# An audio tower on one core: order of the early loads, place of the zeros, order of the steps, and signals of the experts' scatters

**Trace summary.** How to read it: one execution, slowest core, us unless ns; L and a number is a source line. 1 busy time by engine, 2 the same in 40 slices (tenths; PEclk the granted TensorE clock), 3 DMA queues, 4 the chain that set the end, 5 groups by cost and what they waited for, 6 DMA issues and landing times.

```text
span 469.5 us, 8116 instructions
## 1 busy us (share of the span) xinstructions
PE 435.5 (93%) x3284; PEld 372.6 (79%) x3284; DVE 256.7 (55%) x558; ACT 218.4 (47%) x367; POOL 95.0 (20%) x91
## 2 busy tenths in 40 slices
PE   1779997999999999999999979999999999999991
PEld 1257785887788877899979869899898998988981
DVE  3357984446764396984373552734637236355370
ACT  4358651653335333254473633735447146354460
POOL 1037951213200200014300154030120300301001
PEclk9869998999999999999999999999999999999997
DMA  8945244000000003997899999999799497740000
GB/s 257 256 139 161 57 136 118 1 0 1 1 1 1 0 2 135 404 381 286 216 407 406 391 408 360 391 400 391 278 340 373 144 364 291 258 157 19 1 1 26
DMA packets 46303, 93.41 MB, mean 199 GB/s; under 512 B 3442, under 2 KB 3588, under 8 KB 46261
## 3 DMA queue, kind: packets, MB, share of 16 engines
q1 hardware_dynamic: 42679, 84.49, 50.8%
q0 software_dynamic: 2592, 6.47, 4.0%
q10 hardware_dynamic: 990, 1.84, 1.3%
HBM read 82.57 MB, written 10.99 MB: 199 GB/s over the span
## 4 chain that ended last, share of the span: by engine, by line
PE 83%; DMA 6%; DVE 5%; SPq 2%; issue 1%; ACT 1%; POOL 0%; DVEq 0%; POOLq 0%; ACTq 0%
PE ps_s L986 33%; PE ps_p L986 25%; PE ps_t L986 22%; DMA xt<-in_x 3%; SPq L445 2%; DVE stats L723 2%; PE ps_t L1041 1%; DMA raw<-in_w_tok 1%; DMA xs_rows<-h 1%; PE ps_t L1140 1%; DVE nbias L732 1%; PE ps_p L1195 1%; DVE xT_lo L737 1%; DVE wout_lo L737 1%; DVE h L767 1%
## 5 line engine op out<-in xcount | busy, mean ns | idle before, releaser
L986 PE MATMUL ps_s<-xTe,ring 128*128 128x150 f32 x1024 | 136.2, 293 | 3.3 <-issue 2.4
L986 PEld LDWEIGHTS ps_s<-xTe,ring 128*128 128x128 f32 x1024 | 133.2, 191 | 5.8 <-issue 5.8
L737 DVE TENSOR_TENSOR wout_lo<-ring,wout_hi 128x512 fp32r<-128x512 f32 x128 | 84.2, 689 | 23.8 <-ACT wout_hi L688 23.3
L688 ACT ACTIVATE wout_hi<-ring 128x512 fp32r<-128x512 f32 x128 | 78.6, 626 | 7.9 <-PE ps_t L986 3.4
L698 ACT ACTIVATE hmT<-ps_s 128x600 f32<-128x600 f32 x32 | 21.5, 671 | 109.9 <-PE ps_s L986 109.9
L737 DVE TENSOR_TENSOR hm_lo<-hmT,hm_hi 128x512 fp32r<-128x512 f32 x32 | 22.1, 691 | 75.9 <-ACT hm_hi L692 75.9
L986 PE MATMUL ps_t<-wout_hi,hm_hi 128*128 128x512 f32 x128 | 51.7, 404 | 0.5 <-DVE wout_lo L737 0.5
L986 PE MATMUL ps_t<-wout_lo,hm_hi 128*128 128x512 f32 x128 | 50.0, 391 | 0.0
L986 PE MATMUL ps_t<-wout_hi,hm_lo 128*128 128x512 f32 x128 | 49.9, 390 | 0.0
L556 POOL DMA_INDIRECT out<-eorow,to_idx x8 | 8.1, 1015 | 155.3 <-DVE eorow L965 155.0
L986 PEld LDWEIGHTS ps_t<-wout_hi,hm_hi 128*128 128x128 f32 x128 | 24.0, 188 | 8.6 <-DVE wout_lo L737 3.4
(11 more groups left out here) (168 smaller groups left out, 721.1 us busy)
## 6 DMA issues: line engine op xcount, KB each, us to landing
ring<-in_wi SPq DMA_DIRECT2D x32, 1024.0 KB, 14.1
ring<-in_wout SPq DMA_DIRECT2D x32, 1024.0 KB, 14.4
xt<-in_x SPq DMA_DIRECT2D x8, 480.0 KB, 4.3
xs_rows<-h SPq DMA_DIRECT2D x8, 301.2 KB, 5.0
raw<-in_w_tok SPq DMA_DIRECT2D x4, 512.0 KB, 7.0
out<-h SPq DMA_DIRECT2D x8, 240.0 KB
h_rows<-h SPq DMA_DIRECT2D x8, 240.0 KB
xrow<-xs_rows ACTq DMA_DIRECT2D x6, 300.0 KB, 7.6
```

The lines of the kernel that those rows point to most:

```text
L688: nc.scalar.activation(wouts[0][:, n % WB], ring[s][:, n % 4], ACT.Copy).then_inc(wo_hi, 1)
L737: return nc.vector.tensor_tensor(lo, src, hi.bitcast(F32), ALU.subtract)
L986: return nc.tensor.matmul(o, a, b, start=first, stop=last, **kw)
```

**Starting point.**

| what | value |
|---|---|
| time, median of 3 | 470.19 us (469.18 to 472.82) |
| profiled execution: its own time, its span | 471.25 us, 469.5 us |
| busy: TensorE, its weight loads | 435.5 us (93%), 372.6 us (79%) |
| busy: VectorE, ScalarE, GpSimd | 256.7, 218.4, 95.0 us |
| mean granted clock of TensorE | 0.977 |
| granted clock, 0 to 25, 25 to 50, 50 to 75, 75 to 100 us | 0.92, 0.88, 1.00, 0.93 |
| granted clock, 100 to 225 us | 1.00 |
| TensorE busy of 25 us, in 25 to 50 and in 75 to 100 us | 23.37, 22.23 us |
| DMA share in 0 to 25, 25 to 50, 250 to 440 us | 0.85, 0.48, 0.81 |

**Task.**

```python
x = x[:, :240].reshape(64, 15, 1024)
x = layer_norm(x, g1, b1, 1e-6)
h = layer_norm(x @ W + b, g2, b2, 1e-6)              # 1024 -> 512

a = layernorm(h)                                      # linear attention, 16 heads of 32, sequences of 15
q, k, v = elu(a @ Wq.T) + 1, elu(a @ Wk.T) + 1, a @ Wv.T
kv = einsum('bhtd,bhte->bhde', k, v)
z = 1 / (einsum('bhtd,bhd->bht', q, k.sum(2)) + 1e-6)
h = h + einsum('bhtd,bhde,bht->bhte', q, kv, z).reshape(b, t, c) @ Wo.T

t = layernorm(h)                                      # 8 experts, top 1, capacity 150
logits = t @ gate.T;  top1 = argmax(logits);  probs = softmax(logits)
rank = position of the token among those of its expert, kept if rank < 150
h = h + probs[top1] * (gelu(t @ wi[top1]) @ wo[top1])  # 512 -> 2048 -> 512, 0 for dropped tokens
```

**Modification.** Four things change. SyncE issues the third tile's rows ahead of the first square weight, and the constants and the gate after the fifth tile's rows. The zeros stand in three tiles of the values' buffer (`vsb`) instead of the token buffer (`h2`), so the wait for their copies moves from the sixth tile's h_stats on VectorE to its v_copy on ScalarE. The numbers of PLAN are new, which gives each engine another order of steps (all lines of PLAN change; those of the token stage are shown). In the experts, VectorE combines the main rows as soon as their product is done and signals them alone; the rest rows follow with a signal of their own (`o_sb`), for which GpSimd waits between the two scatters and TensorE before it writes the rest's bank again.

```diff
--- before.py
+++ after.py
@@ -55,99 +55,99 @@
 PLAN = {
...
-    "bias_add": (23.23,),
+    "bias_add": (22.34,),
...
-    "embed": (17.14, 25.48, 33.96, 40.26, 46.56, 57.07, 90.95, 101.70,),
-    "embed_b": (22.69, 31.17, 37.47, 43.77, 49.79, 60.30, 93.76, 106.27,),
+    "embed": (17.14, 26.93, 33.96, 40.26, 46.56, 57.07, 90.95, 101.70,),
+    "embed_b": (22.69, 30.08, 37.47, 43.77, 49.79, 60.30, 93.76, 106.27,),
...
-    "gb": (28.99, 30.08,),
-    "gb_copy": (31.15, 31.84,),
+    "gb": (25.84, 32.87,),
+    "gb_copy": (28.13, 34.44,),
...
-    "w_hi": (23.92, 28.13, 35.05, 38.65,),
+    "w_hi": (24.86, 29.00, 38.54, 44.31,),
...
-    "wt_lo": (9.47, 10.26, 12.00, 12.79, 13.58, 14.37, 20.92, 22.13,),
+    "wt_lo": (9.57, 10.36, 12.10, 12.89, 14.40, 15.91, 18.49, 21.79,),
     "xT_hi": (
-        14.57, 15.88, 22.59, 25.91, 30.12, 34.41, 37.37, 40.93, 44.45, 47.44, 53.20, 56.66, 75.89, 83.08, 97.17,
...
+        12.51, 13.82, 23.03, 26.85, 31.28, 33.80, 37.37, 40.53, 43.67, 47.28, 53.34, 57.09, 74.55, 75.19, 97.17,
...
     "xT_lo": (
-        15.47, 20.20, 23.49, 27.58, 31.83, 35.54, 38.52, 42.36, 45.35, 48.75, 54.69, 58.69, 78.87, 83.98, 98.65,
...
+        13.68, 15.19, 23.93, 27.75, 32.18, 34.97, 38.27, 42.39, 44.90, 48.18, 54.68, 58.82, 76.19, 76.91, 98.65,
...
-    "x_rec": (8.80, 19.78, 21.71, 31.41, 38.10, 49.47, 66.42, 75.95,),
...
-    "x_stats": (4.90, 16.20, 17.99, 28.81, 33.75, 43.50, 60.84, 66.84,),
...
+    "x_rec": (8.90, 19.30, 22.60, 31.54, 40.13, 47.60, 63.28, 70.84,),
...
+    "x_stats": (5.00, 16.70, 20.00, 28.89, 36.20, 43.11, 60.68, 68.24,),
...
 }
@@ -352,8 +352,8 @@
             "r_diff", "r_exp", "meta_rdy", "r_oh", "r_ps", "idx_rdy"))
         rest_clear, token_idx, row0_ps, eo0_rdy = (sem(n) for n in ("rest_clear", "token_idx", "row0_ps", "eo0_rdy"))
         counts_rdy, rank_read = sem("counts_rdy"), sem("rank_read")
-        rowT_ps, rowT_sb, hm_ps, g_sb, hm_hi, hm_lo, y_sb = (sem(n) for n in (
-            "rowT_ps", "rowT_sb", "hm_ps", "g_sb", "hm_hi", "hm_lo", "y_sb"))
+        rowT_ps, rowT_sb, hm_ps, g_sb, hm_hi, hm_lo, y_sb, o_sb = (sem(n) for n in (
+            "rowT_ps", "rowT_sb", "hm_ps", "g_sb", "hm_hi", "hm_lo", "y_sb", "o_sb"))
         wo_hi, wo_lo, wo_used, rest_done = sem("wo_hi"), sem("wo_lo"), sem("wo_used"), sem("rest_done")
 
         block = ctx.enter_context(nc.Block())
@@ -424,12 +424,14 @@
             load_wt(3)
             sp.dma_start(xt[:, 1], x_t[1]).then_inc(x_in[1], 16)
             sp.dma_start(gb[:], g2b2b).then_inc(gb_in, 16)
-            load_w(2)
-            sp.dma_start(cst[:], consts).then_inc(c_in, 16)
-            sp.dma_start(gsb[:], gate.rearrange("(k p) e -> p k e", p=P)).then_inc(gate_in, 16)
             for t in range(2, NT):
                 sp.wait_ge(xT_ps, 2 * (t - 1))
                 sp.dma_start(xt[:, t % 2], x_t[t]).then_inc(x_in[t % 2], 16)
+                if t == 2:
+                    load_w(2)
+                elif t == 4:
+                    sp.dma_start(cst[:], consts).then_inc(c_in, 16)
+                    sp.dma_start(gsb[:], gate.rearrange("(k p) e -> p k e", p=P)).then_inc(gate_in, 16)
                 if t < 5:
                     n = t + 1
 
@@ -440,7 +442,7 @@
                         sp.wait_ge(w_lo, KC)
                     load_w(n)
             sp.wait_ge(z_set, 1)
-            z = h2[0:CH, NT - 3:NT].rearrange("p c d -> p (c d)")[:, 0:2 * C2]
+            z = vsb[0:CH, NT - 3:NT].rearrange("p c d -> p (c d)")[:, 0:2 * C2]
             for e in range(E):
                 sp.dma_start(xs_v[e // 2, e % 2], z.rearrange("p (c d) -> p c d", c=2)).then_inc(z_out, 16)
 
@@ -485,7 +487,7 @@
         @block.gpsimd
         def _(pool):
 
-            nc.gpsimd.memset(h2[:, NT - 3:NT], 0.0).then_inc(z_set, 1)
+            nc.gpsimd.memset(vsb[:, NT - 3:NT], 0.0).then_inc(z_set, 1)
             for step, i in schedule:
                 if step == "h_affine":
 
@@ -556,6 +558,8 @@
                 pool.indirect_dma_start(
                     out=out, out_offset=bass.IndirectOffsetOnAxis(ap=to_idx[:, e:e + 1], axis=0),
                     in_=eorow[:, q], in_offset=None, bounds_check=TOKENS - 1, oob_is_err=False).then_inc(eo_out[q], 16)
+                if e >= 1:
+                    pool.wait_ge(o_sb, e + 1)
                 pool.indirect_dma_start(
                     out=quarters(out), out_offset=bass.IndirectOffsetOnAxis(ap=to_idx4[:, e:e + 1], axis=0),
                     in_=eorest[:, q], in_offset=None, bounds_check=KC * TOKENS - 1,
@@ -634,6 +638,8 @@
                                          ACT.Copy).then_inc(aT_hi, 1)
                 elif step == "v_copy":
                     act.wait_ge(v_ps, i + 1)
+                    if i == NT - 3:
+                        act.wait_ge(z_out, Z_COUNT)
                     nc.scalar.activation(vsb[:, i], ps_p[0:TT, bank["v", i]], ACT.Copy).then_inc(v_sb, 1)
                 elif step == "qk_exp":
                     act.wait_ge(qk_ps, i + 1)
@@ -760,8 +766,6 @@
                     rest(part[1], ps_t[:, bank_t["x_turn", i], 0:HT], part[0]).then_inc(xT_lo, 1)
                 elif step == "h_stats":
                     dve.wait_ge(h_ps, i + 1)
-                    if i == NT - 3:
-                        dve.wait_ge(z_out, Z_COUNT)
                     if i == 0:
                         dve.wait_ge(bias_sb, 1)
                     nc.vector.tensor_tensor(h2[:, i], ps_p[0:TT, bank["embed", i]], bcst[:, 2], ALU.add).then_inc(h_evac, 1)
@@ -956,28 +960,35 @@
                             if e == 1:
                                 tokens_of_slots()
 
-                    def combined(e, main, rest):
-
+                    def combined(e, main):
                         q = e % 2
                         dve.wait_ge(res_in[q], 2 * 16 * (e // 2 + 1))
-                        nc.vector.scalar_tensor_tensor(eorest[:, q], rest, rest_meta[:, e, 0:1], res_rest[:, q],
-                                                       ALU.mult, ALU.add)
                         return nc.vector.scalar_tensor_tensor(eorow[:, q], main, slot_meta[:, e, 0:1], res[:, q],
                                                               ALU.mult, ALU.add)
 
+                    def combined_rest(e, rest):
+                        q = e % 2
+                        return nc.vector.scalar_tensor_tensor(eorest[:, q], rest, rest_meta[:, e, 0:1], res_rest[:, q],
+                                                              ALU.mult, ALU.add)
+
                     if e == 0:
+                        dve.wait_ge(wo_used, BLOCKS)
+                        dve.wait_ge(h2_out, 2 * 16 * NT)
+                        nc.vector.tensor_copy(eorow[:, 0], ps_y).then_inc(y_sb, 1)
                         dve.wait_ge(rest_done, 1)
-                        dve.wait_ge(h2_out, 2 * 16 * NT)
-                        nc.vector.tensor_copy(eorest[:, 0], ps_o[:, 0:P])
-                        nc.vector.tensor_copy(eorow[:, 0], ps_y).then_inc(y_sb, 1)
+                        nc.vector.tensor_copy(eorest[:, 0], ps_o[:, 0:P]).then_inc(o_sb, 1)
                     else:
                         if e == 1:
                             dve.wait_ge(y_sb, 1)
-                            combined(0, eorow[:, 0], eorest[:, 0]).then_inc(eo0_rdy, 1)
-                        dve.wait_ge(rest_done, e + 1)
+                            combined(0, eorow[:, 0])
+                            dve.wait_ge(o_sb, 1)
+                            combined_rest(0, eorest[:, 0]).then_inc(eo0_rdy, 1)
+                        dve.wait_ge(wo_used, BLOCKS * (e + 1))
                         if i >= 1:
                             dve.wait_ge(eo_out[q], 2 * 16 * i)
-                        combined(e, ps_y, ps_o[:, 0:P]).then_inc(y_sb, 1)
+                        combined(e, ps_y).then_inc(y_sb, 1)
+                        dve.wait_ge(rest_done, e + 1)
+                        combined_rest(e, ps_o[:, 0:P]).then_inc(o_sb, 1)
 
 
         @block.tensor
@@ -1233,6 +1244,8 @@
                 if e == 0:
                     pe.wait_ge(counts_rdy, 1)
                 tokens = pe.value_load(counts[0:1, e:e + 1], min_val=0, max_val=TOKENS)
+                if e >= 1:
+                    pe.wait_ge(o_sb, e)
                 with pe.If(tokens > P):
                     for n in range(BLOCKS):
                         for c in range(KC):
```

More of the change, by code:

```diff
@@ L57 @@
 PLAN = {
[L58 to L64, removed]
@@ L65 @@
-    "att_hi": (119.83, 128.77, 156.04, 163.94, 177.60, 185.15, 192.70, 199.80,),
-    "att_lo": (122.20, 140.73, 156.94, 166.32, 178.50, 186.07, 193.60, 200.89,),
-    "attend": (117.26, 126.56, 154.24, 162.14, 175.80, 183.35, 190.90, 198.00,),
+    "aT_hi": (50.09, 57.73, 60.56, 65.15, 107.22, 109.76, 114.96, 124.26,),
+    "aT_lo": (51.16, 59.96, 62.47, 67.10, 109.39, 111.95, 115.98, 125.16,),
+    "a_norm": (46.30, 51.71, 58.66, 61.89, 68.50, 106.53, 110.40, 119.97,),
+    "a_rec": (45.62, 48.90, 57.98, 59.54, 67.82, 94.30, 108.97, 119.29,),
@@ L68 @@
```

(99 more changed lines are left out.)

**After the run.** The kernel now needs 3.1% less time.

The kernel after takes 455.29 us (median of 4, 454.98 to 455.73) against 469.69 us of the kernel before in the same measurement (467.66 to 472.82): a ratio of 0.9688, 95% interval 0.9633 to 0.9744. It is faster by 14.4 us, 3.1%. The profiled executions lie further apart, 471.25 and 454.98 us, because that of before was 1.6 us above its median. Their spans, 469.5 and 453.2 us, differ by 16.3 us, and it is this difference that the two traces can explain.

The account below looks back on a forecast made before the run. TensorE was taken to bound the kernel nearly everywhere. Gains of 5 + 3.5 + 1.5 + 2 = 12 us, less 1 us kept back, gave 470.2 - 11 = 459.2 us, range 455.0 to 465.0.

Parts of the forecast that it names:

- the three places: TensorE's wait in the token stage (5 us), its wait at the clearing of the dispatch rows (3.5 us), the tail (2 us).
- the first wait: Token stage: TensorE idles 6.64 us, until 26.63 us, behind VectorE's wait for the third tile's rows; 5 us gained.
- the clock: Granted clock below 1 (0.88 and 0.93) around both waits; a fuller TensorE gives back about 1.5 us, an estimate.
- the reserve: 1 us of the summed gain kept back for new bubbles in the tighter order.
- The third tile's rows: Token stage: issued at 12.06 us, queued behind first square weight, constants and gate; VectorE should pass 5 to 6 us sooner.
- part of the gap stays: Token stage: the second tile's rows land no earlier, so TensorE gains 5 us of its 6.64 us gap.
- The zeros: Clearing of dispatch rows: VectorE waits 7.41 us at the sixth tile, TensorE 3.5 us; all 3.5 us gained.
- The tail: After the main part goes ahead, the rest's scatter starts about 1.29 + 0.74 = 2.0 us earlier.
- The way to the other side: First square weight issued some 6.5 us later, TensorE waits for projections: about 472 us; no chance of its own given.
- The rival: Same as the way to the other side: the later first square weight makes TensorE wait, about 472 us.
- The order of steps: Token stage: second tile's reciprocal ordered before the third's statistics, counted with the loads in the 5 us, no separate share.

**Why the prediction was right, and where its terms missed.**

The forecast was 459.2 us (range 455.0 to 465.0) from 470.2 us; the kernel takes 455.29 us, against 469.69 us for the kernel before in the same measurement, 0.9688 of it (0.9633 to 0.9744). The direction and the three places were right. The gain was 14.4 us where 11 were forecast, and the time lies only 0.3 us inside the range. The terms that missed all missed to the same side: the first wait, the clock and the reserve each made the forecast gain too small. That the time still lies inside the range is in part luck, as one of the four executions, of 454.98 us, doesn't.

**The main cause.** The gain is that of two waits of TensorE, each with the stretch of low clock that followed it, and of a shorter tail. The larger wait was caused by the order of the loads. With only the third tile's rows issued ahead of the first square weight, the constants and the gate, the kernel before went from 469.74 to 461.96 us, 7.8 us (interval 1.1 to 10.3 us), and its 6.64 us gap was gone. With only the zeros moved from the token buffer to the values' buffer it went to 464.72 us, 5.0 us (2.7 to 6.3 us). The scatter's separate signals are worth 1.6 us: with a single signal the kernel after takes 456.89 us. The new order of steps shows no gain of its own: with the old order the kernel after takes 455.83 us. The sum, 7.8 + 5.0 + 1.6 = 14.4 us, is the gain, but it meets it more closely than these intervals can vouch for.

**The third tile's rows.** The prediction said that these rows queue behind the first square weight, the constants and the gate, and that VectorE's wait for them holds back the first two tiles. This held. Issued at 12.06 us in both kernels, they were waited for until 23.31 us before, and are there by 17.06 us after; with the loads alone in their new order, until 16.40 us. The Trainium skill, in "DMA: Bandwidth & Descriptors", section "Queues, rings and completion order", says that each DMA engine consumes the descriptors of a ring in order. The trace agrees for these rows, as the run with the loads alone, with its 16.40 instead of 23.31 us, changed nothing but what is issued when.

**Its size.** The prediction took 5 us, because "part of the gap stays". This step failed: the whole 6.64 us went. After the first tile's first half TensorE has bias matmuls until about 20 us, and the second tile's transposes are ready at 19.74 us, so nothing of the gap is left to see. Its premise, that the second tile's rows land no earlier, failed too. Before, VectorE waited for them:

```profile
15.92 1.29 DVE L723 BATCH_NORM_STATS2 stats<-xt 120x6 f32<-120x512 f32 x2 [1.10 <-DMA xt<-in_x]
```

After, it takes them up at 14.48 us without a wait, and with the loads alone changed at 14.10 us. They are issued ahead of the first square weight in both kernels, so their place in the queue doesn't explain this; that the weight's transfer slowed them fits, but was not tested. How much too low 5 us was for the median execution is open, as the gap itself differs: with the zeros alone moved, and the loads as before, it was 4.95 us.

**The zeros.** The prediction said that VectorE's 7.41 us for the zeros' copies cost TensorE 3.5 us and that all of it goes. This held: no such wait stands in the trace after, and with the zeros back in the token buffer the kernel after waits 5.00 us there and takes 461.02 us, 5.7 us more than without them.

**The clock.** This term was the most mis-sized. The prediction gave 1.5 us for the clock at both places together; it was about 4 us. TensorE's last matmul came 14.3 us sooner, of which the waits are 6.6 + 3.5 = 10.1 us and 4.2 us are left; TensorE's busy time fell by 4.0 us, from 435.5 to 431.5 us, for the same 3284 matmuls. The rows show how: behind the first gap, in the kernel before, matmuls start 0.42 us apart, and 0.23 us apart some three microseconds on:

```profile
28.72 0.63 PE L986 MATMUL ps_p<-wtok_lo,xT_hi 128*120 128x512 f32 x1
29.14 0.63 PE L986 MATMUL ps_p<-wtok_hi,xT_lo 128*120 128x512 f32 x1
...
31.44 0.39 PE L986 MATMUL ps_p<-wtok_hi,xT_lo 128*120 128x512 f32 x1
31.67 0.40 PE L986 MATMUL ps_p<-wtok_hi,xT_hi 128*120 128x512 f32 x1
```

These are the two levels of the clock, 1.2 and 2.4 GHz. The granted clock of 15 to 30 us was 0.70 before and is 1.00 after, and that of 80 to 100 us was 0.94 and is 1.00. That the waits are the cause of the low clock, and not only beside it, is shown by taking one away and putting one back. With the zeros alone moved, the wait of 3.5 us went, the clock of 80 to 100 us rose from 0.94 to 1.00, and the kernel gained 5.0 us. With the zeros put back into the kernel after, a wait of 5.0 us returned and the clock of 60 to 80 us fell from 1.00 to 0.83. The loss can be read from the rows: TensorE worked at half the clock from 26.63 to 30.95 us, which costs 2.2 us, and from about 78.8 to 82.1 us, which costs 1.6 us, 3.8 us in all. The Trainium skill, in "TensorE: Matmul & The Clock Gate", section "Part 1: The HAM clock gate (the "warmup" mystery)", says that the throttled state is the default and that activity releases it. The trace agrees behind the first gap, where the clock is 0.50 over the first 4.3 us of new work and full after it. Behind the 3.5 us wait it fell only at about 78.8 us, 1.0 us after TensorE had resumed at 77.77 us. What the prediction had in hand was enough for a better estimate: the clock of 0.88 over 25 to 50 us is 3 us of full clock lost, and 0.93 over 75 to 100 us is 1.75 us, 4.75 us together at most (some of it lies in idle time), of which it took less than a third.

**The tail.** The forecast of 2.0 us, from 1.29 us of one scatter issue and 0.74 us of the main combination, held: from TensorE's last matmul to the end it was 9.9 us and is 8.0 us, and 9.9 us again with a single signal.

**The reserve.** The prediction kept 1 us back for new bubbles in the tighter order. There are none: apart from the first tile's wait no wait of TensorE for another engine is longer than 1 us in the trace after.

**The way to the other side.** The rival was that the first square weight, issued some 6.5 us later, would come too late. It fell: the weight was issued later, but did not land later. The DMA rows tell the time from issue to landing, before

```profile
raw<-in_wv SPq DMA_DIRECT2D x1, 1024.0 KB, 13.9
raw<-in_wk SPq DMA_DIRECT2D x1, 1024.0 KB, 10.5
```

and after

```profile
raw<-in_wv SPq DMA_DIRECT2D x1, 1024.0 KB, 6.5
raw<-in_wk SPq DMA_DIRECT2D x1, 1024.0 KB, 6.8
```

Issued at 5.53 us before and at 12.43 us after, the first square weight landed at 5.53 + 13.9 = 19.4 us and at 12.43 + 6.5 = 18.9 us. The second, issued at 15.03 and 14.96 us, landed at 25.5 and 21.8 us; that the constants no longer stood before it fits this, but was not tested alone. In neither kernel did TensorE wait for them.

**The sum.** 6.6 + 3.5 + 4.2 + 2.0 = 16.3 us is the difference of the two spans. The medians differ by 14.4 us. The profiled execution of before was 1.6 us above its median, and how long VectorE waits for the third tile's rows with the old loads differs by execution: until 23.31 us in the kernel before, 21.70 us with the zeros alone moved and 22.85 us in the kernel after with the old loads. That this is what spreads the times of before (467.66 to 472.82 us, against 454.98 to 455.73 us after) fits these rows but was not shown.

**The order of steps.** The prediction named the second tile's reciprocal, now ahead of the third's statistics, beside the loads, and gave neither a share. With the old loads in the kernel after, TensorE has the second tile's transposes at 21.12 us instead of 26.63 us, although VectorE waits for the late rows until 22.85 us, and the kernel takes 458.34 us, 3.1 us more than the kernel after. With the new loads the order is worth nothing that can be told. So taking the loads away alone would have valued them at 3.1 us, and putting them in alone at 7.8 us.

**What to carry to other kernels.**

A wait of TensorE should be priced at its length plus the slow stretch behind it, and the granted clock in the windows behind the wait gives that second part directly: here 3.5 us of waiting were worth 5.0 us by the medians, and 3.5 + 1.6 = 5.1 us by the rows. What comes later can give a part back, as where a wait of 5.0 us with 2.4 us of clock behind it cost 5.7 us in the end, so the whole kernel has to be measured too. When an engine stands at a transfer, look at what was issued ahead of that transfer on the same queue and when it is needed; large loads that are needed later can be issued behind small ones that are needed now. And where a change has two remedies for one wait, undo each and also apply each alone, since one undone shows only what the other can't cover.

**What was not expected of the hardware.**

The first square weight was issued 6.9 us later and landed 0.5 us sooner (18.9 against 19.4 us). The stretch of slow matmuls behind a wait was seen after waits of 3.2, 3.5, 5.0 and 6.6 us alike, and cost 1.6 us beside the 3.5 us one. The length of a wait doesn't settle it: within the experts the clock was 0.57 behind idle times of 2.43 us (kernel before) and 2.35 us (kernel after), and 1.00 behind 2.70 us (loads alone changed) and 2.62 us (zeros put back). This is worth about 1.7 us (0.43 x 4 us) from one profile to the next, and its cause is open. The drain behind the last scatter's issue, 6.4 us, was the same with the main scatter issued 1.3 or 3.5 us ahead of it.
